# Message passing over 200,000 edges: SyncE fetches 36 tiles of rows by byte addresses in place of 24 by row numbers

### Which function is being tuned?

```python
def _L0_gnn_ref(x, edge_index, edge_attr, W_edge, b_edge, eps, W1, b1, W2, b2):
    ea = edge_attr @ W_edge.T + b_edge
    src, dst = (edge_index[0], edge_index[1])
    msg = relu(x[src] + ea)
    aggr = segment_sum(msg, dst, num_segments=N_NODES)
    h = (1.0 + eps) * x + aggr
    h = relu(h @ W1.T + b1)
    return h @ W2.T + b2

def _L1_gnn_ref(feat, src, dst, W, b):
    m = relu(feat[src]) + 1e-7
    a = softmax of m over the edges of each dst, per feature
    return (feat + segment_sum(a * m, dst)) @ W + b

h = maximum(layernorm(x), 0)
x = x + _L0_gnn_ref(h, ...)
h = maximum(layernorm(x), 0)
x = x + _L1_gnn_ref(h, ...)
```

### Which lines change?

SyncE fetches the first tile of chunks 4, 8 and 12 of every sixteen. VectorE multiplies the source numbers of these tiles by 384 in the planning, into the buffer `soft`; SyncE loads the results from there, and uses them as byte offsets into a view of `table0` as bytes. Per two chunks it fetches 48 rows, running 240 rows ahead.

```diff
-FETCH = 32
 GROUP = 16
+OWN = (4, 8, 12)
+FETCH = len(OWN) * P // (IS // 2)
+AHEAD = 5 * FETCH
...
-        single = sb("single", [P, 2, D])
-        single_src = sb("single_src", [1, 2, P], I32)
+        single = sb("single", [P, len(OWN), D])
...
+        fetch_at = soft[:, :, :, :].rearrange("p a b d -> p (a b d)")[:, 0:NC // IS * P].bitcast(I32)
...
+        table0_bytes = table0.rearrange("n d -> (n d)").bitcast(U8)
...
-            def fetch_rows(h, lo, n):
+            def fetch_rows(i, lo, n):
 
                 for at in range(lo, lo + n, GROUP):
-                    nodes_of = load(sp, single_src[0:1, h, :], at, GROUP, [N - 1] * GROUP)
-                    for k, node in enumerate(nodes_of):
-                        sp.dma_start(single[at + k:at + k + 1, h, :], table0[bass.ds(node, 1), :]
+                    h, row = at // P, OWN[at // P] * T
+                    firsts = load(sp, fetch_at[row:row + 1, :], i * P + at % P, GROUP, [(N - 1) * 4 * D] * GROUP)
+                    for k, first in enumerate(firsts):
+                        sp.dma_start(single[at % P + k:at % P + k + 1, h, :].bitcast(U8),
+                                     table0_bytes[bass.ds(first, 4 * D)].rearrange("(a d) -> a d", a=1)
                                      ).then_inc(single_in[h], 16)
...
-            sp.wait_ge(single_list[0], 16)
+            sp.wait_ge(fetch_ready, 1)
             fetch_rows(0, 0, P // 2)
             sp.wait_ge(tail_out, 7)
...
-            fetch_rows(0, P // 2, P // 2)
-            load_list(1, 0)
+            fetch_rows(0, P // 2, AHEAD - P // 2)
+
+            def fetch_turn(i, u):
+
+                at = (u * FETCH // 2 + AHEAD) % (len(OWN) * P)
+                turn = i + (u * FETCH // 2 + AHEAD) // (len(OWN) * P)
+                for h in range(len(OWN)):
+                    lo, hi = max(at, h * P), min(at + FETCH, (h + 1) * P)
+                    if lo < hi:
+                        if lo == h * P and h < 2:
+                            sp.wait_ge(add_first, i * IS + OWN[h] + 1)
+                            sp.sem_inc(fetches_begun, 1)
+                        fetch_rows(turn, lo, hi - lo)
+
             with sp.Fori(0, NC // IS - 1) as i:
                 for u in range(0, IS, 2):
...
-                    fetch_rows(1 - u // RS, u % RS // 2 * FETCH, FETCH)
+                    fetch_turn(i, u)
                     edges_after(i * IS + u, u // 2 % 2)
...
-                gather(rows[:, u % RS], table0, index[:, u % IS], rows_in[u % RS],
-                       tiles if u % RS < RS - 1 else T - 1)
+                gather(rows[:, u % RS], table0, index[:, u % IS], rows_in[u % RS], tiles, int(u % IS in OWN))
...
+            dve.wait_ge(tile_src_in, 16)
+            nc.vector.tensor_scalar(fetch_at, t_src[:, 0:NC // IS * P].bitcast(I32), 4 * D, None, ALU.mult
+                                    ).then_inc(fetch_ready, 1)
...
-                nc.vector.tensor_tensor(by_bank[:, 0], by_bank[:, 0], first, ALU.add).then_inc(add_first, 1)
+                if at not in OWN:
+                    nc.vector.tensor_tensor(by_bank[:, 0], by_bank[:, 0], first, ALU.add).then_inc(add_first, 1)
+                else:
+                    h = OWN.index(at)
+                    nc.vector.tensor_tensor(by_bank[:, 0, 1:TH], by_bank[:, 0, 1:TH], first[:, 1:TH],
+                                            ALU.add).then_inc(add_three, 1)
+                    dve.wait_ge(single_in[h], (turn + 1) * (16 * P))
+                    nc.vector.tensor_tensor(by_bank[:, 0, 0], by_bank[:, 0, 0], single[:, h],
+                                            ALU.add).then_inc(add_first, 1)
+                    dve.wait_ge(add_three, turn * len(OWN) + (h + 1))
```

More of the change, by code:

```diff
@@ L35 @@
 I32 = mybir.dt.int32
+U8 = mybir.dt.uint8
 ALU = mybir.AluOpType
@@ L331, in gnn_kernel @@
         rows_in = [sem(f"rows_in{u}") for u in range(RS)]
-        single_in = [sem(f"single_in{h}") for h in range(2)]
-        single_list = [sem(f"single_list{h}") for h in range(2)]
+        single_in = [sem(f"single_in{h}") for h in range(len(OWN))]
+        fetch_ready = sem("fetch_ready")
         add_three = sem("add_three")
@@ L454, in load_edges @@
                              edge_t[:, bass.ds(c * CE, CE * NS // 2)]).then_inc(edges_in[half], 16)
[L456 to L460, removed]
-            def fetch_rows(h, lo, n):
-                for at in range(lo, lo + n, GROUP):
-                    nodes_of = load(sp, single_src[0:1, h, :], at, GROUP, [N - 1] * GROUP)
-                    for k, node in enumerate(nodes_of):
-                        sp.dma_start(single[at + k:at + k + 1, h, :], table0[bass.ds(node, 1), :]
+            def fetch_rows(i, lo, n):
+                for at in range(lo, lo + n, GROUP):
+                    h, row = at // P, OWN[at // P] * T
[3 more added lines that the diff above has]
+                                     table0_bytes[bass.ds(first, 4 * D)].rearrange("(a d) -> a d", a=1)
                                      ).then_inc(single_in[h], 16)
@@ L486, in _ @@
             for half in range(2):
-                load_list(0, half)
-            for half in range(2):
                 load_edges(half * NS // 2, half)
@@ L531, in _ @@
                         index_after(i * IS + (u + 2 - RS), u // RS)
-                        load_list(i + (1 + u // RS), 1 - u // RS)
+                sp.wait_ge(add_first, i * IS + (OWN[2] + 1))
+                sp.sem_inc(fetches_begun, 1)
             for c in range(NC - IS - NS, NC - NS, 2):
[L534 to L538, removed]
+                if c < NC - IS - NS + 6:
+                    fetch_turn(NC // IS - 1, c - (NC - IS - NS))
                 edges_after(c, c // 2 % 2)
@@ L541, in _ @@
                     index_after(c + 2 - RS, 0)
-            sp.wait_ge(single_list[0], (NC // IS + 1) * 16)
             with sp.If(fast_of(sp) > 0):
@@ L615, in _, with gather @@
             nc.gpsimd.memset(zone[D:P, 0:NS * CE], 1.0).then_inc(filled, 1)
-            def gather(into, table, at, signal, tiles=T):
-                for t in range(tiles):
+            def gather(into, table, at, signal, tiles=T, skip=0):
+                for t in range(skip, tiles):
                     nc.gpsimd.indirect_dma_start(
@@ L1281, in _ @@
             pair_i, high_i = by_tile(t_src, I32), by_tile(t_dst, I32)
+            dve.wait_ge(fetch_ready, 1)
             chain(nc.vector.scalar_tensor_tensor(pair_i, pair, float(NJ), by_tile(t_src, I32), ALU.mult, ALU.add))
@@ L1390, in add_rows @@
                 first, second = (rows[:, u % RS, h * TH:(h + 1) * TH, :] for h in range(2))
+                turn, at = i + u // IS, u % IS
                 rounds = i * (IS // RS) + (1 + u // RS)
-                own_tiles = T if u % RS < RS - 1 else T - 1
+                landed = {OWN[0] % RS: rounds * (T - 1), 0: turn * (2 * T - 1) + (T if at == 0 else 2 * T - 1)
+                          }.get(u % RS, rounds * T)
                 dve.wait_ge(ea_first, i * IS + (u + 1))
-                dve.wait_ge(rows_in[u % RS], rounds * (16 * own_tiles))
-                nc.vector.tensor_tensor(by_bank[:, 0], by_bank[:, 0], first, ALU.add).then_inc(add_first, 1)
+                dve.wait_ge(rows_in[u % RS], landed * 16)
+                if at not in OWN:
[8 more added lines that the diff above has]
+                    dve.wait_ge(add_three, turn * len(OWN) + (h + 1))
                 dve.wait_ge(sum_done, i * IS + (u + 3))
@@ L1400, in add_rows @@
                 dve.wait_ge(ea_done, i * IS + (u + 1))
[L1401 to L1410, removed]
+                nc.vector.tensor_tensor(by_bank[:, 1], by_bank[:, 1], second, ALU.add).then_inc(add_done, 1)
                 dve.wait_ge(add_done, i * IS + (u + RS + 1))
```

### What does the profiler show before the change?

One profiled execution on the slowest core, in us unless ns is written; L12 is line 12 of the kernel. 1 busy time (PEld: TensorE's weight loads), 2 busy tenths in 40 slices (PEclk: granted clock), 3 DMA queues, 4 the chain that ended last, 5 costly groups with the idle time before them and its releaser, 6 DMA issues.

```text
span 2462.7 us, 55370 instructions
## 1 busy us (share of the span) xinstructions
PE 1813.4 (74%) x11222; PEld 1441.7 (59%) x11223; DVE 1932.1 (78%) x4725; ACT 763.8 (31%) x1324; POOL 1744.3 (71%) x1799
## 2 busy tenths in 40 slices
PE   3787676777776677777677666667767677898998
PEld 2365555665555555555555555555555556687886
DVE  9999899888888788888788788878888977354543
ACT  5000112222233334334444444444445455000000
POOL 4777777777777777777777777777777740577762
PEclk9889998998889888988988999988889887899999
DMA  5234344444445444444444544544445436876773
GB/s 161 39 83 102 93 99 114 109 119 114 112 113 132 119 119 122 126 123 131 123 131 130 145 129 130 137 134 136 138 136 141 133 98 207 297 260 232 261 257 117
DMA packets 172927, 345.00 MB, mean 140 GB/s; under 512 B 72996, under 2 KB 127117, under 8 KB 158545
## 3 DMA queue, kind: packets, MB, share of 16 engines
q1 hardware_dynamic: 33688, 153.14, 21.0%
q0 software_dynamic: 61008, 99.84, 17.4%
q10 hardware_dynamic: 77990, 89.82, 10.7%
HBM read 247.95 MB, written 94.68 MB: 139 GB/s over the span
## 4 chain that ended last, share of the span: by engine, by line
POOL 48%; issue 21%; SPq 10%; PE 9%; DMA 4%; DVE 4%; ACT 1%; DVEq 1%; POOLq 0%; ACTq 0%
POOL rows_buf L619 41%; SPq L467 7%; POOL nodes_buf L619 4%; POOL features_buf L619 4%; PE ps L905 3%; DMA rows_buf<-table,index 3%; SPq L390 2%; PE ps L821 2%; PE ps L705 2%; PE ps L692 1%; DVE zone L1435 1%; PE ps L722 1%; DMA table<-features_buf 1%; PE ps L896 1%; SPq L391 1%
## 5 line engine op out<-in xcount | busy, mean ns | idle before, releaser
L619 POOL DMA_INDIRECT rows_buf<-table,index x1539 | 1503.4, 977 | 477.9 <-issue 461.6
L821 PE MATMUL ps<-zone,planes 128*128 128x400 f16 x2352 | 592.4, 375 | 395.5 <-DVE zone L1435 274.4
L1435 DVE TENSOR_SCALAR zone<-iota_c,planes 128x400 f16<-128x400 int16 x2352 | 659.9, 333 | 81.5 <-issue 57.1
L1041 ACT ACTIVATE features_buf<-ps 128x800 f16<-128x800 f32 x392 | 328.2, 837 | 1226.6 <-PE ps L821 1222.1
L821 PEld LDWEIGHTS ps<-zone,planes 128*128 128x128 f16 x2352 | 246.3, 105 | 581.2 <-issue 524.2
L705 PE MATMUL ps<-wet,zone 128*128 128x96 f32 x3136 | 431.9, 291 | 155.8 <-DVE features_buf L1398 97.8
L705 PEld LDWEIGHTS ps<-wet,zone 128*128 128x128 f32 x3136 | 401.0, 202 | 215.8 <-DVE features_buf L1398 136.4
L692 PEld LDWEIGHTS ps<-onehot,features_buf 128*96 128x96 f32 x3120 | 456.1, 189 | 33.2 <-issue 19.5
L692 PE MATMUL ps<-onehot,features_buf 128*96 128x128 f32 x3120 | 474.5, 303 | 0.0
L1184 DVE TENSOR_TENSOR planes<-ps,planes 128x1536 f16<-128x1536 f32 x196 | 341.6, 1743 | 0.0
L1044 ACT ACTIVATE ps<-zeros 128x800 f32<-128x800 f32 x392 | 329.9, 842 | 12.5
(11 more groups left out here) (192 smaller groups left out, 954.0 us busy)
## 6 DMA issues: line engine op xcount, KB each, us to landing
counts<-features_buf ACTq DMA_DIRECT2D x392, 200.0 KB
zone<-edge_t SPq DMA_DIRECT2D x98, 768.0 KB
single<-table SPq DMA_DIRECT2D x3072, 0.4 KB
rows_buf<-counts SPq DMA_DIRECT2D x24, 1600.0 KB
rows_buf<-table,index POOLq DMA_INDIRECT x1539
planes<-counts SPq DMA_DIRECT2D x12, 1600.0 KB
table<-planes SPq DMA_DIRECT2D x5, 840.0 KB
final<-residual ACTq DMA_DIRECT2D x48, 48.0 KB
```

What stands on the lines that cost most here:

```text
L619: nc.gpsimd.indirect_dma_start(out=into[:, t, :], out_offset=None, in_=table, in_offset=bass.IndirectOffsetOnAxis(ap=at[:, t:t + 1], axis= ...
L821: nc.tensor.matmul(count_ps[:, bass.ds(banks[k], WC)], row_hot[:, u % 2, g * GS + k, :], pair_hot[:, g * GS + k, :], start=False, stop=Fal ...
L1041: nc.scalar.activation(count_out[:, k], bank, ACT.Copy, accum_out=row_sum[:, bass.ds(p, 1)]).then_inc(moved, 1)
L1435: last = nc.vector.tensor_scalar(pair_hot[:, k, :], iota_c[:, :], step_pair[:, bass.ds(i * (IS * SC) + (u * SC + k), 1)], None, ALU.is_equal)
```

### What were the times without the change?

| What | Before |
|---|---|
| median of 3 runs | 2454.93 us (2448.92 to 2457.04) |
| profiled execution, its time and span | 2464.5 us, 2462.7 us |
| busy: PE, DVE, POOL, ACT | 74%, 78%, 71%, 31% of the span |
| single-row fetches on SyncE | 3072, in 192 groups of 16, 0.41 us from one start to the next in a group |
| register load ahead of a group (L390) | 1.23 us, median |
| fused register operations behind it (L391) | 0.19 and 0.17 us |
| operations on a register at the list loads (L511) | 9, for 13 sources and 13 destinations |
| issue of an edge load (L453) | 322 ns, median; the first in the loop at 135.4 us |
| SyncE's waits: for VectorE's adds (L447), for the edge product (L453) | 98.2 us, 90.9 us |
| chain that ended last, its largest share | POOL rows_buf L619, 41% |

### What was expected?

SyncE's queue was to bound the edge loop at 22.0 us per two chunks; start, ninety turns and twelve last chunks end it near 2270 us instead of 2016 us, +255 us: 2710 us, range 2635 to 2755 us.

### Did it help?

Slower: a run takes 12.4% more time than it did.

The changed kernel takes 2760.14 us (median of 4 runs, 2757.06 to 2768.18), the kernel before 2455.98 us beside it. The ratio is 1.1242, with a 95% interval of 1.1214 to 1.1271: 304 us more.

What follows compares the result with a forecast made beforehand.

Steps and rivals of the forecast that it cites:

- The main cause: SyncE's queue in the edge loop: three fetch groups and the edge load take 22.0 us per two chunks, now the limit.
- The gain of 15 us from 12 gathers fewer: GpSimd's gathers in the edge loop: 12 taken away at 1.28 us each, worth at most 15 us.
- What a byte address saves: SyncE's row fetches: fused operation and gap go, 75 ns in 15 of 16 fetches, 1.1 us a group; the move stays.
- the forecast group of 7.1 us: SyncE's group of 16 row fetches: 7.1 us from start to start, down from 8.20 us.
- The first edge load: Edges of chunk 4 on SyncE: issued about 183 us, behind 176 + 48 rows (14 groups) after list loads over at 83.8 us.
- ninety more turns of 22.0 us: SyncE in the edge loop: turns of three groups and an edge load lead to the edges of chunk 184 at 2165 us.
- the 17 us that the forecast counted: SyncE in the kernel before: two groups and the edge load take about 17 of 19.4 us per two chunks.
- The twelve last chunks: End of the edge loop, after the edges of chunk 184: 8.5 us each, ending the loop near 2270 us.
- The late first edges: Edges of chunk 4 wait behind SyncE's fetches until about 183 us; even without the move, this would eat most of 15 us.
- The strongest way to the other side: SyncE's move vanishes too: groups of 6.1 us, 19.0 us per two chunks, up to 2440 us; chance of faster 0.05.

### Why the prediction had the direction right and the size too small

The forecast was 2710 us with a range up to 2755 us; the kernel takes 2760.14 us, 304 us slower instead of 255 us.

**The main cause** was foreseen, and the runs show it: SyncE's queue has more to issue than the loop gives it time for. Three groups of 16 single-row DMAs and an edge load take 21.9 us per two chunks in the mean, 22.4 us with the returns of the loop, where the gathers need 19.4 us; the edge loads stand behind the rows in the same queue, and TensorE waited 595.0 us for them. With the 128 row DMAs of a tile replaced by one DMA of the table's first 128 rows (which leaves out the choice of the rows), the kernel took 2439.76 us; with 24 tiles in place of 36, by the same byte addresses, 2458.38 us; with 36 tiles and the multiplication put back on SyncE 3143.67 us.

**The gain of 15 us from 12 gathers fewer** was right in size (2439.76 us against 2454.91 us where SyncE was free). In the changed kernel it never shows, because GpSimd no longer sets the pace.

**What a byte address saves** was placed right: the multiplication goes, the move that stands ahead of each fetch stays. Its size was put too small, 75 ns for a fetch and 1.1 us for a group of 16; measured were 0.09 us (0.41 to 0.32 us from start to start) and 1.35 us. That the forecast group of 7.1 us nevertheless agrees with the measured mean of 7.05 us is luck: it was worked out from a quick group of 8.20 us, where the mean of the kernel before is 8.42 us, and the two errors cancel. The first edge load came at 175.3 us, not at 183 us: about 6 us of this were gained before the last list load (83.8 us before the change, 78.0 us after it), as the 64 fetches ahead of the list loads became quicker too and the forecast had left them as they were, and 2 us in the 14 groups behind it.

**The term that was mis-sized is "ninety more turns of 22.0 us".** They were to take 1980 us and took 2019.6 us, since the forecast left out the return of SyncE's loop of sixteen chunks, the jump back to the loop's start. The chain of waits of the changed kernel at the end of a pass (start us, us, what; L526 is the loop itself):

```profile
1225.94 0.05 SPq L526
1225.99 5.33 issue
1231.32 0.07 SPq L526
```

Between the jump and the next operation SyncE does nothing for 5.33 us; the ten returns in the chain from 160 to 2190 us have 4.27 to 5.46 us, 49.5 us together. The 90 turns took 2194.94 - 175.34 = 2019.6 us; without the returns 1970.1 us, or 21.9 us each, close to the forecast 22.0 us. The trace of the kernel before holds such returns too; this is its first (L516 is the loop there):

```profile
258.45 0.06 SPq L516
258.51 4.83 issue
263.34 0.05 SPq L516
```

From this return to the next SyncE waited for nothing, and the pass of sixteen chunks took it 146.0 us, that is 18.3 us per two chunks and not the 17 us that the forecast counted; the gathers' pace gives 155 us. In the whole kernel before SyncE's queue had 189 us of waits for the edge product and for the adds, and in this slack a return cost nothing. A queue that becomes the limit has to be counted with all of its instructions, the loop's own among them.

**The twelve last chunks** were put at 8.5 us each and 105 us together, to the end of the loop at 2270 us. From the edge load at 2194.94 us to the add of the last chunk at 2316.5 us were 121.6 us, 17 us more: 8.8 us pass from the load's issue to the first add, one chunk has 18.1 us, with VectorE's additions to the nodes in it (5.42 us), and the last five have 10.2 to 10.4 us. The change did not slow these chunks: from the first add of the first of them to the add of the last are 112.7 us, and 111.8 us in the kernel before, which has such a long chunk near its end too (17.0 us). So 8.5 us a chunk was too little from the start, and the 8.8 us ahead of the first add were left out. The four parts are: returns +50, turns without them 1970 us instead of the 1982 us from 183 to 2165 us, -12, start -8, last chunks +17, together +47 us. They carry the end of the loop from the forecast 2270 us to the measured 2316.5 us (2016.1 us before).

**The late first edges**, told as a part of the sum, are no cost of their own. With SyncE fetching 144 rows ahead in place of 240 the first edge load came 41 us earlier, and SyncE's last fetch still ended near 2196 us, where the changed kernel has 2195 us. What changed was the number of chunks left behind the last fetch, 8 instead of 12, and the kernel took 2723.32 us, 37 us less.

**The strongest way to the other side**, the move vanishing with the multiplication, did not happen: the changed kernel has 4608 moves for 4608 fetches.

### What carries over to other kernels?

Before work is moved to an engine that looks idle, count its queue in the stretch concerned: starts of its instructions from one turn to the next, loads of registers and the loop's return included, against the period of the present limit. Here SyncE could carry 32 rows per two chunks with little time to spare (a pass of sixteen chunks in 146.0 us, against 155 us of gathers) and not 48, and what broke was not the rows but the other loads behind them in the same program. When a queue is the limit, moving an instruction earlier in it gains only what is left behind the queue's last instruction. The page "DMA: Bandwidth & Descriptors" of the Trainium skill, in its "Rules for kernel authors", says that spreading DMAs over several issuing engines saves nothing but sequencer issue time; here issue time is exactly what was short, as 4608 DMAs of 384 bytes were issued at 0.32 us each. That the edge loads on another engine's queue would help was not tried.

### What did the runs show of the hardware?

A DMA written in bytes, one row of 384 elements, is issued as fast as one of 96 float32 elements: 228 ns median for both, and a kernel with 24 such tiles is as fast as before.

The backward jump of SyncE's loop cost 4.27 to 5.46 us at each of ten passes, with no wait between the jump and the next instruction. The body between two jumps holds 384 fetches, 905 instructions in all, and 180 us. In the kernel before, with 256 fetches and 848 instructions, the returns took 4.83 to 5.26 us in the first four passes and 2.52 to 2.83 us in the six later ones; with 24 tiles by byte addresses (615 instructions) 2.38 to 2.83 us. With the row fetches left out, 45 instructions are left in the body, and the return took 0.12 to 0.14 us. At the end of the eleventh pass, where the jump is not taken, 0.04 us passed in the changed kernel. The Trainium skill, "Runtime: NRT & Kernel Launch", section "Instruction fetch mechanics", says that a taken branch to a target outside the small instruction window forces a fetch of it by DMA, and that the engine stalls until it is there. The traces agree as far as they go: an idle stretch right behind a taken jump, of nothing that the profile names, which is gone where the jump is not taken and nearly gone where the body is short. No run here isolates that it is the fetch of instructions, and why a return took 5 us in some passes and 2.5 us in others stays open.
